# Two attentions and two expert layers: gate taken three iterations late, second attention re-divided among the engines, no setup block, contiguous one-hots

### Which function is being tuned?

```python
x = x + xattn0(layernorm(x), ctx, ctx, mask)       # 16 heads of 8, softmax, out @ Wo + bo
t = rmsnorm(layernorm(x)) * norm_scale             # first expert layer; its input is added back too
vals, idx = top_k(t @ gate_w.T + gate_b, 4); w = softmax(vals)
x = x + layernorm(x) + sum_k w_k * (swiglu(t @ w1[e_k] + b1[e_k]) @ w2[e_k].T + b2[e_k])
x = x + xattn1(layernorm(x), ctx, ctx)             # with rotary positions on Q and K
u = layernorm(x)
vals, idx = top_k(softmax(u @ gate.T), 2); w = vals / sum(vals)
x = x + sum_k w_k * ((silu(u @ w1[e_k].T) * (u @ w3[e_k].T)) @ w2[e_k].T)
```

### Which lines change?

The setup block goes: its loads (packed into two arrays, `casts` and `fixed`) and conversions are issued inside the first attention's block, between its first iterations. In both attentions the gate and what leads to it (`expert_rows`, turning the rows) work on iteration i-3 instead of i-2, the gate's logits have PSUM columns of their own in the shared bank, and the gate stands ahead of the output projection. In the second attention POOL only gathers and takes the powers; ACT spreads K and Q over the heads (8 activations), normalises and copies the maxima; DVE sums four gathered rows in one reduction, since the first experts now multiply their results by the routing weights, which are gathered with the rows (rows of 136 numbers instead of 128) and picked by three small DVE instructions in each group. The one-hots of `slots` are laid out with k outside, so that a matmul reads contiguous numbers.

```diff
-        with nc.Block() as block:          # setup: 35 loads, conversions, waits for all of them
-            ...
+        def setup():                       # the same work as functions, called in the first attention
+            ...
             def bodies(eng, body, rest=None):
                 at = lambda n: body(Step(0, n, base), lambda k: 0 <= n + k < ITERS)
                 for n in range(-4, 4):
                     at(n)
+                    if n == -1 and rest:
+                        rest(eng)
...
                 def _(pool):
+                    def body_with_gathers(i, on):
+                        if on(5):
+                            gather(i.at(5), 0)
+                        if on(-2):
+                            scale_outputs(i.at(-2))
+                        if on(5):
+                            gather(i.at(5), 1)
+                        if on(3):
+                            scale_inputs(i.at(3))
+                        if on(5):
+                            gather(i.at(5), 2)
+                        if on(-4):
+                            keep_top(i.at(-4))
+                        if on(5):
+                            gather(i.at(5), 3)
...
                 def _(dve):
+                    def combine(i):
+                        q = i.par
+                        hold(dve, gathered[q], (i.half + 1) * 16 * 2 * K0)
+                        nc.vector.tensor_reduce(rows_sum.rearrange("p (i d) -> p i d", i=2),
+                                                gb[q].rearrange("p (i k d) -> p i d k", i=2, k=K0), AX.X, ALU.add
+                                                ).then_inc(s["row_sum"], 1)
+                        hold(dve, s["row_sum"], i.n + 1)
+                        nc.vector.tensor_tensor(tiles(X, i), tiles(X, i), rows_sum.rearrange("p (i d) -> p i d", i=2),
+                                                ALU.add).then_inc(s["combined"], 1)
-                    def combine(i, k):
-                        ...
-                            last = nc.vector.scalar_tensor_tensor(
-                                xt, gb[q][:, at:at + D], wts[:, bass.ds(i.n * 2 + j, 1), k], xt,
-                                ALU.mult, ALU.add)
+                    def body_with_sums(i, on):
+                        # score_unit(i) x4, divide(i-1), weigh and rotate (i+1), read_logits(i-3), stats(i+3),
+                        # combine(i+4), add_output(i-1), choose(i-3), output_stats(i-1)
...
                     def projections(i):      # ACT
                         if layer:
                             act.wait_ge(s["rope"], i.n + 1)
-                            for j in range(pool_heads, 4):
-                                for dst, src in ((Kbd, Kt), (Qbd, Qt)):
+                            for dst, src, done in ((Kbd, Kt, "kbd"), (Qbd, Qt, "qbd")):
+                                for j in range(4):
                                     last = nc.scalar.activation(
                                         dst[i.par].rearrange("p (b j k) -> p b j k", b=4, j=4)[:, :, j, :],
                                         src[i.par].rearrange("p (b k) -> p b k", b=4), ACT.Copy,
                                         scale=head_of[:, j:j + 1])
+                                last.then_inc(s[done], 1)
...
                         if on(1) and not layer:
                             projections(nx)
+                        if on(2) and layer:
+                            normalise(ex)
+                        if on(0) and layer:
+                            act.wait_ge(s["mx_psum"], i.g + 1)
+                            nc.scalar.activation(mxT, R_[:, 0:2 * P], ACT.Copy).then_inc(s["mx_here"], 1)
...
                     def body(...):           # PE, both attentions
-                        if on(-2):
-                            pe.wait_ge(s["tt"], pp.g + 1)
-                            if on(-1):
-                                pe.wait_ge(s["added"], pv.g + 1)
-                            ...              # gate(i-2), after output(i-1)
+                        if on(-3):
+                            gate(p3)         # waits for tt(i-3) and logits; into R_[:, 2 * D:]
+                        ...                  # next_values(i+1) in the second attention
+                        if on(-1):
+                            if on(-3):
+                                pe.wait_ge(s["logits"], p3.g + 1)
+                            output(pv)
...
                         nc.vector.tensor_tensor(                        # slots
-                            oh[:, c * 512 * K:(c + 1) * 512 * K].rearrange("p (i e k) -> p i e k", i=w, k=K),
+                            oh[:, c * 512 * K:(c + 1) * 512 * K].rearrange("p (n e r) -> p n e r", n=K * w, r=4),
...
+                    def row_weights(i):                                 # DVE, first experts, in each group
+                        dve.wait_ge(slots_in[i.quad], (i.fourth + 1) * 16 * GROUP)
+                        ...
+                        nc.vector.tensor_tensor(ck(own), rows[:, :, D + K0:ROW], tile_e[...], ALU.is_equal)
+                        nc.vector.tensor_tensor(ck(own_w), ck(own), rows[:, :, D:D + K0], ALU.mult)
+                        nc.vector.tensor_reduce(row_w[i.quad], ck(own_w), AX.X, ALU.add).then_inc(e["weighed"], 1)
...
-                            nc.vector.tensor_copy(YE[pv.par], Y_[:, :]).then_inc(e["y"], 1)
+                            nc.vector.tensor_tensor(YE[pv.par]..., Y_[:, :]..., row_w[pv.quad]..., ALU.mult
+                                                    ).then_inc(e["y"], 1)
```

More of the change, by code:

```diff
@@ L55 @@
 ARENA = 15904
+ROW = D + 2 * K0
 class Step:
@@ L225, in _, with fill @@
[L225 to L228, removed]
+            def fill(dve):
+                nc.vector.memset(mask_u8.bitcast(F32), 0.0).then_inc(mask_zero, 1)
+                nc.vector.memset(power[:], -0.5)
                 nc.vector.memset(ones_b[:], 1.0)
@@ L231, in _, with convert @@
                 nc.vector.memset(mx[:], 0.0)
[L232 to L246, removed]
+            def convert(dve):
+                dve.wait_ge(const_in, 32)
+                nc.vector.tensor_copy(before[:], before_f)
                 nc.vector.tensor_copy(seq_of[:], seq_f)
@@ L274, in _, with output_bias @@
                                                        bo3[q][:], ALU.mult, ALU.add).then_inc(bo_split, 1)
[L275 to L280, removed]
+                dve.wait_ge(b_in, 32)
+                nc.vector.tensor_copy(parts[0], part_f).then_inc(b_moved, 1)
+                dve.wait_ge(b_moved, 1)
+                nc.vector.tensor_tensor(rest, part_f, parts[0], ALU.subtract).then_inc(b_moved, 1)
+                dve.wait_ge(b_moved, 2)
+                nc.vector.tensor_copy(parts[1], rest).then_inc(b_moved, 1)
+                dve.wait_ge(b_moved, 3)
+                nc.vector.tensor_tensor(parts[2], rest, parts[1], ALU.subtract).then_inc(b_moved, 1)
+                for k in range(K0):
+                    nc.vector.memset(flags[:, k:k + 1], float((K0 - k) * FLAG))
+                    nc.vector.scalar_tensor_tensor(rank_of[:, k * P:(k + 1) * P], ident[:], float((K0 - k) * FLAG),
+                                                   before_f, ALU.mult, ALU.add)
+            def output_bias(pe):
+                pe.wait_ge(const_in, 32)
+                pe.wait_ge(wm_in, 16)
                 for q in range(2):
@@ L356, in bodies @@
                         body(Step(m, c, base), lambda k: True)
-                for n in range(ITERS - 4, ITERS + 3):
+                for n in range(ITERS - 4, ITERS + 5):
                     at(n)
@@ L380, in _ @@
                         load(Step(0, n, base))
+                        if not layer and n == 0:
+                            constants["load_constants"](sp)
+                        if not layer and n >= 2:
+                            constants["load_experts"](sp, n - 2)
+                    if not layer:
+                        constants["store_bias_parts"](sp)
                     if layer:
@@ L392, in _, with gather @@
                     if layer:
-                        sp.wait_ge(expert_in, 64)
+                        sp.wait_ge(expert_in, 160)
+                    else:
+                        sp.wait_ge(b_in, 80)
                 @block.gpsimd
                 def _(pool):
-                    def gather(i, half):
-                        q = i.par
-                        if half == 0:
-                            if not (isinstance(i.n, int) and i.n < 2):
-                                pool.wait_ge(s["combined"], (i.n - 1) * K0)
-                            nc.gpsimd.tensor_copy(gi[q].rearrange("p (i k) -> p i k", i=2),
-                                                  tiles(slot, i)).then_inc(s["index_copied"], 1)
-                            hold(pool, s["index_copied"], i.n + 1)
-                        for k in range(half * K0, (half + 1) * K0):
+                    def gather(i, k):
```

(167 more changed lines are left out.)

447 lines of the change are left out of this document (209 added, 238 removed).

### Where does the old version spend its time?

The page is one execution under the profiler, slowest core; times in us unless marked ns, Lnnn a source line. Parts: engine busy times, 40 slices in busy tenths (PEclk is TensorE's granted clock), DMA queues, the critical chain, the costliest instruction groups (busy, mean ns, idle before and its releaser), DMA issues. The chain is left out here.

```text
span 2328.3 us, 57993 instructions
## 1 busy us (share of the span) xinstructions
PE 1679.3 (72%) x21070; PEld 1211.0 (52%) x21071; DVE 1185.7 (51%) x3087; ACT 802.7 (34%) x1786; POOL 1177.9 (51%) x1598
## 2 busy tenths in 40 slices
PE   2999997485887777783777777677774279997770
PEld 1666664133665665562445455445552157775550
DVE  3677776772443443443676666666668012222332
ACT  1666664451222222221233322332234034442330
POOL 2666664005555555527565556656520734335536
PEclk9999998697898888995787787887785589998995
DMA  4111110001222222251311111111100112222222
GB/s 155 37 37 37 37 38 19 2 6 54 77 79 69 79 75 71 74 68 50 114 40 38 32 41 37 39 32 41 39 13 1 52 46 57 60 55 64 73 69 72
DMA packets 140657, 120.87 MB, mean 52 GB/s; under 512 B 21475, under 2 KB 126731, under 8 KB 140043
## 3 DMA queue, kind: packets, MB, share of 16 engines
q0 software_dynamic: 26112, 53.53, 9.9%
q1 hardware_dynamic: 114206, 65.84, 9.1%
q10 hardware_dynamic: 240, 0.12, 0.0%
HBM read 78.45 MB, written 40.97 MB: 51 GB/s over the span
## 5 line engine op out<-in xcount | busy, mean ns | idle before, releaser
L1316 POOL DMA_INDIRECT arena<-expert_rows,token_of_slot x432 | 411.2, 952 | 526.7 <-issue 270.5
L425 POOL TENSOR_TENSOR arena<-arena,head_of 128x1024 f32<-128x1024 f32 (+1 forms) x128 | 187.6, 1486 | 222.1 <-DVE arena L599 170.2
L408 POOL DMA_INDIRECT arena<-slot_results,arena x256 | 250.4, 978 | 92.8 <-issue 64.7
L1665 DVE TENSOR_TENSOR arena<-bank,arena 128x352 f32<-128x352 f32 x144 | 75.5, 524 | 340.7 <-ACT arena L1644 268.4
L1598 PE MATMUL bank<-W,arena 128*128 x576 | 207.8, 486 | 18.1 <-issue 11.4
L655 ACT ACTIVATE arena<-bank 128x512 f32<-128x512 f32 x256 | 132.3, 602 | 202.6 <-PE bank L815 179.8
L1479 DVE TENSOR_SCALAR arena<-bank 128x256 f32<-128x256 f32 x144 | 61.0, 424 | 251.1 <-remote 134.3
L1612 PE MATMUL bank<-W,arena 128*128 (+1 forms) x864 | 128.9, 287 | 80.2 <-issue 54.0
L1612 PEld LDWEIGHTS bank<-W,arena 128*128 128x128 f32 (+1 forms) x864 | 119.8, 200 | 124.7 <-issue 118.5
L1411 PE MATMUL bank<-W,arena 128*128 x576 | 184.4, 417 | 0.0
L1272 POOL DMA_INDIRECT arena<-slot_results,slot x128 | 121.5, 949 | 113.2 <-DVE arena L1289 43.7
(11 more groups left out here) (191 smaller groups left out, 3675.3 us busy)
## 6 DMA issues: line engine op xcount, KB each, us to landing
slot_results<-arena SPq DMA_DIRECT2D x108, 256.0 KB
arena<-in_ctx SPq DMA_DIRECT2D x64, 128.0 KB
expert_rows<-arena SPq DMA_DIRECT2D x64, 128.0 KB
arena<-expert_rows,token_of_slot POOLq DMA_INDIRECT x432
W<-in_w SPq DMA_DIRECT2D x1, 4096.0 KB
X<-in_x SPq DMA_DIRECT2D x32, 128.0 KB, 2.1
arena<-slot_results,arena POOLq DMA_INDIRECT x256
out_x<-arena SPq DMA_DIRECT2D x32, 128.0 KB
```

Source lines behind the costliest of these rows:

```text
L408: nc.gpsimd.indirect_dma_start(out=gb[q][:, k * D:(k + 1) * D], out_offset=None, in_=ys, in_offset=bass.IndirectOffsetOnAxis(ap=gi[q][:, k ...
L425: nc.gpsimd.tensor_tensor(dst[i.par].rearrange("p (b j k) -> p b j k", b=4, j=4)[:, :, 0:n, :], src[i.par].rearrange("p (b k) -> p b k", b ...
L1316: nc.gpsimd.indirect_dma_start(out=XE[n % R][:, c * D:(c + 1) * D], out_offset=None, in_=ts, in_offset=bass.IndirectOffsetOnAxis(ap=token_ ...
```

### How long did it take before?

| what | before |
|---|---|
| median of 3 runs | 2312.7 us |
| the profiled execution, its own time | 2329.71 us |
| its span in the profile | 2328.3 us |
| instructions | 57993 |
| PE busy | 1679.3 us (72%) |
| DVE busy | 1185.7 us (51%) |
| ACT busy | 802.7 us (34%) |
| POOL busy | 1177.9 us (51%) |

### What was predicted before the run?

A ring of waits through the gate and DVE's residual add was taken to hold the second attention's iterations; 180 - 7 + 28 + 7 + 3 - 10 = 201 us gave near 2110, put at 2120 us for clock doubt, range 2045 to 2215.

### Faster or slower?

Change in run time: +0.71%.

The changed kernel takes 2332.2 us (median of 10 runs, 2323.3 to 2341.5) against 2316.4 us before (10 runs): ratio 1.0071, 95% interval 1.0049 to 1.0092. A clear gain was forecast (2120 us); the kernel is 0.7% slower, and the interval leaves out equality.

The account below looks back on a forecast made before the run.

Parts of the forecast that it names:

- POOL, counted by its own busy time: Second attention: POOL keeps eight gathers an iteration, near 10 us with their issue gaps, and stays below 13 us.
- The ring of the second attention: Gate waiting for DVE's residual add holds each iteration; ring shortens by 3.7 us, iteration 21.4 to 15.7, saving 180 us.
- A denser PE gets more clock: Second attention: PE, granted a clock of 0.80 before, should be granted more once denser; no size given.
- The DVE sum: Second attention: DVE loses 3.2, 1.3 and 0.4 us an iteration, gains about 1.7; from 14.0 to some 11 us busy.
- The start: Before and in the first attention: 28 us from dropping setup, about 7 from contiguous one-hots, about 3 from the first attention.
- the contiguous one-hots: One-hots of `slots` laid out contiguously for the matmuls that read them: about 7 us gained.
- The first experts: Three small DVE instructions in each of 72 groups and longer rows cost about 10 us.
- The sum: Whole kernel: 180 - 7 + 28 + 7 + 3 - 10 = 201 us gained, so near 2110 us.
- The way to a slower kernel that was named: DVE's instructions stall experts' groups 1.5 us each (108 us), second attention gains nothing, spreads on ACT: about 2385 us; slower 0.02.

### Why was the prediction wrong?

The main cause: in the second attention POOL's indirect gathers of routed rows hold up PE's dense runs of small matmuls, and the rebuilt stage puts them right on such a run. The changed kernel is 0.7% slower than the one before (ratio 1.0071); with only these 256 gathers replaced by ordinary DMAs of equal size, issued by SP from fixed places, it is 10.1% faster than the one before (2075.0 against 2305.4 us, ratio 0.8987).

- **POOL, counted by its own busy time, "stays below 13 us".** This is the step that failed. The figure is right (69.8 us of POOL's time for 7 iterations, 10.0 each), but the prediction gave the gathers no price on PE. In the changed kernel, the 64 matmuls that multiply the attention probabilities with V take 9.2 us an iteration while POOL gathers beside them, and 1.1 us when nothing is gathered; PE idles 35.1 us per 7 iterations before them (4.7 before the change). With ordinary DMAs in place of the gathers, an iteration of the changed kernel falls from 21.3 to 13.6 us, and one of the kernel before from 21.2 to 17.1. The trace of before had the sign: PE idle for "issue" in the 64 small matmuls of the turned scores (scores with keys and queries exchanged; 7.7 us) and in the values (4.6 us), in the iterations where gathers ran beside them.
- **The ring of the second attention.** The step: the late gate no longer waits for DVE's residual add, so the chain of waits that closes an iteration is 3.7 us shorter, and an iteration takes 15.7 us. The mechanism is right: the gate's wait of 25.3 us per 7 iterations is gone, and the scores start 2.8 us after the rotated Q and K instead of 6.1, 3.3 us sooner. What failed is that the time won in one place was lost in another, at the values; the iteration takes 21.3 us, against 21.2 before. So 173 us of net gain, expected here, became a loss of 8. Of the 5.7 us expected per iteration, only 3.7 came from the ring; the other 2.0, or 64 us in all, had no row behind them but the hope for a higher clock.
- **A denser PE gets more clock.** It did not come about: the granted clock was 0.81 in the changed kernel's stretch (0.80 before). Without gathers it was 0.99 in the changed kernel and 0.81 in the kernel before. The 13.6 us an iteration of the changed kernel without gathers, less than the 15.7 forecast, include what the higher clock gives; so that its 2075 us lie near the forecast 2120 does not prove the terms of the sum.
- **It is not the bytes.** Gathering 32 numbers a row instead of 128 leaves PE's idle time at 35.4 us and the kernel at 2331.8 us. What disturbs PE goes with the number of gathered rows, or with who issues them and how, and not with their size. The Trainium skill, "DMA: Bandwidth & Descriptors", section "SWDGE vs HWDGE vs iDMA", says that transfers issued from GpSimd have their descriptors computed by software on its cores, and those issued from SP by hardware. The profile agrees so far as its DMA queues are named: software_dynamic for the gathers, hardware_dynamic for SP's transfers.
- **By what path PE is held up stays open.** It is not the clock: at the same 0.81, the kernel before with its gathers replaced has no gap in the values. It is not that POOL is late: it waited 65.5 of 150 us for DVE. For the rest the profile says only that PE waited for no semaphore. The Trainium skill, "Runtime: NRT & Kernel Launch", section "Instruction fetch mechanics", says that each engine's sequencer fetches its instructions by a DMA queue of its own. The trace does not bear such a fetch out as the cause: the instruction queues moved one packet in the stretch of the changed kernel, in which PE stood still 67 times in the values, and none in the kernel before, in which it stood still 28 times in small matmuls.
- **The DVE sum.** Forecast 14.0 to about 11 us busy; 84.4 us for 7 iterations is 12.1. About 1.7 us of new work had been expected; the sum of four rows with its add takes 2.4 us (1.95 and 0.43), and two small steps of the statistics that POOL did before take 0.7 more. It cost nothing on the path, as DVE still had idle time.
- **The start.** Forecast 28 us for the setup, 7 for the contiguous one-hots (a term without a row behind it) and 3 for the first attention, 38 in sum; measured 43.6 us. The first transposes moved from 39.9 to 10.6 us, 29.3 us. The 32 matmuls that read the one-hots of the first routing took 14.66 us before and 9.53 after, 5.1 us less. The remaining 9.2 us fall to the first attention, whose iterations went from 10.6 to 10.0 us: a term three times too small.
- **The first experts.** Forecast 10 us for three small DVE instructions a group and longer rows; the stage lost 30.3 us in the profiled pair. Each instruction is only 0.17 us, yet leaving the three and POOL's wait for them out takes 42 us off the stage (538.7 to 496.6 us) and brings the kernel to 2283.5 us, ratio 0.9880 (0.9818 to 0.9942) to before. The term was sized by busy time. The new dependence is in the trace: POOL's next gather now waits for DVE (75.1 us between 760 and 1070 us). That this wait is what costs the 42 us is likely, and not shown by itself.
- **The sum.** Of the profiled pair: 43.6 us won at the start, 0.4 behind it, 30.3 lost in the first experts, 8.0 in the second attention, 0.7 won at the end, -6 in all. The medians say +16. The first experts vary: 506.7 us in the profile of before and 488.1 in another profile with the same code for that stage, against 537 to 557 us in four profiles with the changed code. With 488.1 their loss is 49 us and the sum +12, near the medians.
- **The way to a slower kernel that was named** had both halves nearly right in kind (the DVE instructions hurt, the second attention gains nothing) and blamed ACT's spreads for the second; without gathers those spreads allow 13.6 us an iteration.

### What carries over to other kernels?

Before you close a wait on PE, look at what else runs at the time into which the work moves: a run of small matmuls beside POOL's indirect gathers took eight times as long here (9.2 us for 1.1), though no semaphore, no bandwidth and no busy share tells so. Idle time marked "issue" inside a dense run of matmuls is the sign; taking the gathers out in a throw-away kernel tells in one run what they cost. And price a small instruction that feeds another engine's buffer release by the wait it creates, not by its length.

### What did the runs show of the hardware that was not expected?

- With eight gathers of 128 rows an iteration took 21.3 us, with 128-byte rows as with 512-byte rows; with eight ordinary DMAs of the same size from SP it took 13.6 us, with no gap in the values at all (at a granted clock of 0.99 instead of 0.81).
- The effect is on dense runs. The softmax denominators (16 matmuls of 256 columns each, right behind the values) ran beside the last two gathers of the iteration that was looked at without gaps between them.
- Matmuls of 512 bf16 columns whose streamed operand lies contiguous started 0.22 us apart at a granted clock of 1.00; with that operand's numbers 8 bytes apart, 0.46 us. At a clock of 0.50, in the second routing, contiguous numbers and numbers 4 bytes apart both took 0.43 us.
- A VectorE reduction over 1024 numbers a partition with the summed numbers 128 apart took 1.95 us, a maximum over 512 numbers from PSUM, 64 contiguous ones at a time, 0.68 us.
